# Feed-forward products by a seven-product block scheme, with sums of operands formed on the vector engines

### What is the reference?

```python
q, k, v = split(layernorm(x) @ Wqkv + bqkv)
a = softmax(q @ k.T / sqrt(256)) @ v @ Wo + bo
x = x + layernorm(a)                              # x1
n = layernorm(x)
h = silu(n @ W_gate.T) * (n @ W_up.T)             # 2048 x 2752
y = h @ W_down.T
out = x + layernorm(y)
```

### Which lines change?

The feed-forward stage works in two passes of 1,024 tokens (two blocks of 512) in place of four blocks. Two chunks of hidden columns by two halves of C, against two token blocks by two halves of C, form a 2x2 block product. It is done with seven block products of 12 matmuls, from sums and differences of the operands. Sums of the activations (S1 to S4) are made once for each pass, sums of the gate and up weights (TT1 to TT4) for each pair on GpSimd, and those of the down weights once, during attention, stored to DRAM. Products that share a partial sum continue in the same PSUM bank; ScalarE copies the shared partial out in between and VectorE adds it later.

```diff
+            def product(P_, p, j):
+                ...
+                if j == 2:
+                    pe.wait_ge(e1_done, gp + 1)
+                if j == 3:
+                    pe.wait_ge(e5_done, gp + 1)
+                if j == 4:
+                    pe.wait_ge(u2_done, gp + 1)
+                if j == 6:
+                    pe.wait_ge(c22_done, gp + 1)
+                pe.wait_ge(w_low, n + 1)
+                for c in range(KH):
+                    mm = three(pe, ps[:, 4 * (p % 2) + BANK_OF[j], :], lambda h: slots[:, n % SLOTS, h, cols(c)],
+                               lambda h: xc[XC_OF[j]][:, h, c, :], j in (0, 1, 5) and c == 0, c == KH - 1, j != 5)
+                mm.then_inc(slot_used, 1)
+            def gates(P_):
+                for p in range(PAIRS):          # 21 pairs, PRODS = 7, KH = 4
+                    for j in range(PRODS):
+                        product(P_, p, j)
```

with `XC_OF = (A11, S1, S2, S4, S3, A12, A22)` and `BANK_OF = (0, 1, 0, 1, 0, 2, 0)`. On the other engines:

```diff
 GpSimd, per pair
+                pool.tensor_tensor(tt[:, TT1, :], w_raw[:, raw + Q12, :], w_raw[:, raw + Q11, :], ALU.subtract)
+                pool.tensor_tensor(tt[:, TT2, :], w_raw[:, raw + Q22, :], tt[:, TT1, :], ALU.subtract)
+                pool.tensor_tensor(tt[:, TT3, :], w_raw[:, raw + Q22, :], w_raw[:, raw + Q12, :], ALU.subtract)
+                pool.tensor_tensor(tt[:, TT4, :], w_raw[:, raw + Q21, :], tt[:, TT2, :], ALU.subtract)
 ScalarE, after products 0, 1 and 2, and the high part of each of the seven weight blocks (seven products ahead)
+                act.copy((e1, e5, u2)[j][:], ps[:, 4 * (p % 2) + BANK_OF[j], :]).then_inc(
+                    (e1_done, e5_done, u2_done)[j], 1)
+                act.copy(slots[:, n % SLOTS, HIGH, :], source(n)).then_inc(w_high, 1)
 VectorE, after products 3, 4 and 5, and the low part of each weight block
+                    dve.tensor_tensor(dst, bank, u2[:], ALU.add).then_inc(c12_done, 1)
+                    dve.tensor_tensor(dst, bank, e5[:], ALU.add).then_inc(c22_done, 1)
+                    dve.tensor_tensor(dst, bank, e1[:], ALU.add).then_inc(c11_done, 1)
+                    low(slots[:, n % SLOTS, LOW, :], source(n), slots[:, n % SLOTS, HIGH, :]).then_inc(w_low, 1)
```

The hidden values no longer stay in SBUF: GpSimd makes their four sums for each pair of chunks, seven blocks of 256 KB are stored to DRAM (`hsp_dram`), and the output is computed in 7 products of 11 steps, each step loading a hidden and a weight block of 256 KB into a ring of four raw pairs:

```diff
+                sp.dma_start(w_raw[:, tile, :], hsp_dram[P_, i, k, :, :]).then_inc(d_loaded[s % 4], 16)
+                sp.dma_start(w_raw[:, tile + 1, :], part).then_inc(d_loaded[s % 4], 16)
 TensorE
+                for i in range(PRODS):
+                    for k in range(KP):          # 11
+                        n = step_alloc(P_, i * KP + k)
+                        pe.wait_ge(w_low, n + 2)
+                        for b in range(TPB):     # 4
+                            mm = three(pe, ps[:, (4 if i % 2 == 0 else 0) + b, :],
+                                       lambda h: slots[:, n % SLOTS, h, cols(b)],
+                                       lambda h: slots[:, (n + 1) % SLOTS, h, :],
+                                       k == 0 and i in (0, 1, 5), k == KP - 1, i != 5)
```

```diff
+            for t in range(2, TILES):            # GpSimd, unrolled in place of a loop
+                if 3 <= t < TILES - 1:
+                    rstd(norm_l, t - 3, 0)
+                if t - 2 < KP:
+                    down_sums(t - 2)             # four differences of 128x512
 VectorE, in tile t
+                    row_stats(norm_l, 0, x1_tile)
+                    moments(norm_l, 0)
+                    dve.tensor_scalar(x1n[:, u % 2, :], x1_tile[:], ...)
```

After the last matmul of the kernel, all four token tiles of the last block go through statistics and normalisation, one after another, VectorE first and then the residual sum on GpSimd:

```diff
+            for i in range(TPB):
+                y_stats(1, 1, i)
+                if i > 0:
+                    y_norm(1, 1, i - 1)
+                y_moments(1, 1, i)
+            y_norm(1, 1, TPB - 1)
```

More of the change, by code:

```diff
@@ L43, with pair_alloc, step_alloc, is_gate @@
 HIGH, LOW = 0, 1
-assert 2 * REST == P and FULL == CPI * DOWN + 1 and ITEMS % 2 == 0
+KH = KC // 2
+PASSES = 2
+PAIRS = FULL
+MIXED = PAIRS - 1
+KP = UPS // 2
+PRODS = 7
+STEPS = PRODS * KP
+SLOTS = 7
+RESTS = 3
+PER = RESTS + PRODS * PAIRS + 2 * STEPS
+SHORT = UPS + DOWN
+LNT = TILES - TPB
+A11, A12, A22, S1, S2, S3, S4 = range(7)
+Q11, Q21, Q12, Q22 = range(4)
+TT1, TT3, TT2, TT4 = range(4)
+HA11, HS1, HS2, HS4, HS3, HA12, HA22, HA21 = range(8)
+YC11, YC12, YC21, YC22 = range(4)
+def pair_alloc(P_, p, j):
+    return P_ * PER + RESTS + PRODS * p + j
+def step_alloc(P_, s):
+    return P_ * PER + RESTS + PRODS * PAIRS + 2 * s
+def is_gate(p):
+    return p % 2 == 0 and p < MIXED
+def is_up(p):
+    return p % 2 == 1
+def pair_buffer(p):
+    return (p + 1) % 2
+def pair_loads(P_, p):
+    return 32 * (P_ * ((PAIRS + 1) // 2) + (p + 1) // 2 + 1) if p % 2 else 32 * (P_ * ((PAIRS + 1) // 2) + p // 2 + 1)
+def rest_loads(P_):
+    return 32 * (P_ * ((PAIRS + 1) // 2) + 1)
+def t_count(P_, p, rank):
+    return P_ * (1 + 4 * PAIRS) + (1 if p else 0) + 4 * p + rank
+def rest_t_count(P_):
+    return P_ * (1 + 4 * PAIRS) + 5
+def step_loads(P_, s):
+    return 32 * (P_ * len(range(s % 4, STEPS, 4)) + s // 4 + 1)
+def silu_count(P_, p, rank):
+    return P_ * 42 + 2 * p + rank
+def h_count(P_, p, rank):
+    n = PAIRS // 2
+    return P_ * (3 * n + 2) + (3 * (p // 2) if p < MIXED else 3 * n) + rank
+def pair_k(p):
+    return KP - 1 if p == MIXED else (p - 1) // 2
 def transformer_block(nc, x, xt, wqkv, bqk, bv, wo, bo, wffn, out):
@@ L83, in transformer_block @@
     o_t = at("o_t", 108, [2, KD, P], F32R)
[L85 to L93, removed]
+    xc = [at(f"xc{i}", 16 * i, [2, KH, BLOCK], F32R) for i in range(7)]
+    xc_raw = [at(f"xc_raw{i}", 16 * i + 8, [KH, BLOCK]) for i in range(7)]
+    s4_raw = at("s4_raw", 128, [KH, BLOCK])
+    x1n_tall = at("x1n_tall", 96, [TPB, C])
+    res_all = at("res_all", 0, [2, TPB, C])
+    y_all = at("y_all", 112, [4, TPB, BANK])
+    e1 = at("e1", 112, [BLOCK])
+    u2 = at("u2", 114, [BLOCK])
+    e5 = at("e5", 116, [BLOCK])
+    gs = at("gs", 118, [4, BLOCK])
+    hs = at("hs", 128, [8, BLOCK])
+    x1n = at("x1n", 128, [2, C])
+    res = at("res", 144, [2, C])
+    h_rest = at("h_rest", 144, [2, BLOCK])
+    xt_tile = at("xt_tile", 148, [KC, P])
+    tt = at("tt", 152, [4, BLOCK])
+    w_raw = at("w_raw", 160, [8, BLOCK])
+    slots = at("slots", 176, [SLOTS, 2, BLOCK], F32R)
     ident = at("ident", 204, [P])
@@ L180, in cols @@
+    res_loaded = [sem("res_loaded0"), sem("res_loaded1")]
+    yn_done, y_summed, out_stored = sem("yn_done"), sem("y_summed"), sem("out_stored")
     def cols(i, width=P):
         return bass.ds(i * width, width) if type(i) is not int else slice(i * width, (i + 1) * width)
[L184 to L188, removed]
@@ L198, in transformer_block, with three, pair_source @@
[L198 to L199 removed]
+    def three(pe, dst, stat, mov, first, last, reread=False):
+        pe.matmul(dst, stat(HIGH), mov(HIGH), start=first, stop=False, skip_group_check=reread)
+        pe.matmul(dst, stat(HIGH), mov(LOW), start=False, stop=False, skip_group_check=reread)
+        return pe.matmul(dst, stat(LOW), mov(HIGH), start=False, stop=last, skip_group_check=reread)
+    def pair_source(p, j):
+        raw = 4 * pair_buffer(p)
+        return (w_raw[:, raw + Q11, :], tt[:, TT1, :], tt[:, TT2, :], w_raw[:, raw + Q22, :],
+                tt[:, TT3, :], w_raw[:, raw + Q21, :], tt[:, TT4, :])[j]
@@ new lines, in rest_source, with step_source, source, piece @@
+    def rest_source(j):
+        return w_raw[:, (Q11, Q21, Q12)[j], :]
+    def step_source(s, which):
+        return w_raw[:, 2 * (s % 4) + which, :]
+    def source(n):
+        r = n % PER
+        if r < RESTS:
+            return rest_source(r)
+        r -= RESTS
+        if r < PRODS * PAIRS:
+            return pair_source(r // PRODS, r % PRODS)
+        r -= PRODS * PAIRS
+        return step_source(r // 2, r % 2)
+    def piece(tile, h, part=None):
+        if part is None:
+            return tile[:, 2 * h:2 * h + 2, :]
+        return tile[:, part, 2 * h:2 * h + 2, :]
@@ L332, in down @@
[L332 to L356, removed]
+            def quarters(item, start):
+                return wffn[item, :, start:start + 2 * BLOCK].rearrange("p (q n) -> p q n", q=2)
@@ L359, in _ @@
+            gates(1)
+            downs(1)
+            for T in range(2):
+                for i in range(TPB):
+                    store_out(1, T, i)
+            sp.wait_ge(out_stored, 16 * TILES)
         @block.gpsimd
@@ new lines, in sum_s4 @@
+            def sum_s4(P_, h):
+                if h == 0:
+                    pool.wait_ge(xc_loaded[S4], 16 * P_ + 16)
+                pool.wait_ge(s2_done, 2 * P_ + h + 1)
+                pool.tensor_tensor(piece(raw_of(P_, S4), h), piece(raw_of(P_, S4), h), piece(raw_of(P_, S2), h),
+                                   ALU.subtract).then_inc(s4_done, 1)
+            rstd(norm_a, TILES - 2, 0)
+            sum_x1(TILES - 2)
+            for h in range(2):
+                sum_s3(0, h)
+            for h in range(2):
+                sum_s4(0, h)
@@ new lines, in gates @@
+            def gates(P_):
+                for p in range(PAIRS):
+                    if p + 1 < PAIRS:
```

(236 more changed lines are left out.)

994 lines of the change are left out of this document (609 added, 385 removed).

### What did one profiled run look like?

How to read it: one execution, slowest core, us unless ns; L and a number is a source line. 1 busy time by engine, 2 the same in 40 slices (tenths; PEclk the granted TensorE clock), 3 DMA queues, 4 the chain that set the end, 5 groups by cost and what they waited for, 6 DMA issues and landing times.

```text
span 1848.4 us, 22492 instructions
## 1 busy us (share of the span) xinstructions
PE 1819.5 (98%) x8408; PEld 1511.6 (82%) x8408; DVE 835.0 (45%) x1205; ACT 481.2 (26%) x725; POOL 162.8 (9%) x184
## 2 busy tenths in 40 slices
PE   7999999999999999999999999999999999999997
PEld 5788888888888888888888888888888888888886
DVE  7865766685333442244344423444343234433323
ACT  3233433342222222222222222222222122222221
POOL 4420211221000000011000000110000001000001
PEclk9999999999999999999999999999999999999999
DMA  6311111142222323323324224332232323323231
GB/s 264 114 68 58 45 68 68 68 159 103 101 103 91 136 80 123 128 102 113 125 91 153 74 102 158 114 113 92 110 138 70 146 99 132 113 110 119 98 123 48
DMA packets 36026, 199.73 MB, mean 108 GB/s; under 512 B 4896, under 2 KB 5024, under 8 KB 18848
## 3 DMA queue, kind: packets, MB, share of 16 engines
q1 hardware_dynamic: 36000, 199.39, 29.7%
HBM read 182.59 MB, written 16.79 MB: 108 GB/s over the span
## 4 chain that ended last, share of the span: by engine, by line
PE 95%; DVE 2%; DMA 1%; issue 0%; POOL 0%; ACT 0%; SPq 0%; DVEq 0%; POOLq 0%; ACTq 0%
PE ps L186 29%; PE ps L188 29%; PE ps L187 28%; PE ps L1223 3%; PE ps L1116 2%; PE ps L1224 2%; PE ps L1168 1%; PE ps L1361 1%; PE ps L1169 1%; DVE norm_x_stats L663 0%; DMA x_tile<-x 0%; DMA norm_rows<-stats_dram 0%; DVE xt_f L705 0%; DVE x1n_t L682 0%; ACT xn_t L463 0%
## 5 line engine op out<-in xcount | busy, mean ns | idle before, releaser
L682 DVE TENSOR_TENSOR w_sb<-w_raw,w_sb 128x1024 fp32r<-128x1024 f32 x260 | 309.6, 1230 | 828.3 <-ACT w_sb L521 733.3
L186 PE MATMUL ps<-x1n_t,w_sb 128*128 128x512 f32 x1376 | 535.5, 389 | 0.2 <-DVE x1n_t L682 0.2
L188 PE MATMUL ps<-x1n_t,w_sb 128*128 128x512 f32 x1376 | 535.3, 389 | 0.0
L187 PE MATMUL ps<-x1n_t,w_sb 128*128 128x512 f32 x1376 | 535.3, 389 | 0.0
L521 ACT CAST w_sb<-w_raw 128x1024 fp32r<-128x1024 f32 x248 | 248.2, 1050 | 941.1 <-PE ps L188 909.6
L186 PEld LDWEIGHTS ps<-x1n_t,w_sb 128*128 128x128 f32 x1376 | 258.3, 188 | 54.0 <-issue 0.6
L187 PEld LDWEIGHTS ps<-x1n_t,w_sb 128*128 128x128 f32 x1376 | 258.3, 188 | 53.7
L188 PEld LDWEIGHTS ps<-x1n_t,w_sb 128*128 128x128 f32 x1376 | 258.3, 188 | 53.6
L186 PE MATMUL ps<-w_sb,h_t 128*128 128x512 f32 x672 | 262.6, 391 | 0.0
L188 PE MATMUL ps<-w_sb,h_t 128*128 128x512 f32 x672 | 261.6, 389 | 0.0
L187 PE MATMUL ps<-w_sb,h_t 128*128 128x512 f32 x672 | 261.4, 389 | 0.0
(11 more groups left out here) (117 smaller groups left out, 1703.0 us busy)
## 6 DMA issues: line engine op xcount, KB each, us to landing
w_raw<-wffn SPq DMA_DIRECT2D x124, 1024.0 KB, 4.8
t_tile<-x_dram SPq DMA_DIRECT2D x32, 512.0 KB, 6.5
x_res<-x SPq DMA_DIRECT2D x16, 512.0 KB, 3.3
x_dram<-x_tile SPq DMA_DIRECT2D x16, 512.0 KB, 2.7
out<-y_tile SPq DMA_DIRECT2D x15, 512.0 KB, 2.9
xt_f<-xt SPq DMA_DIRECT2D x6, 1024.0 KB, 8.8
w_raw<-wffn SPq DMA_DIRECT2D x12, 512.0 KB, 3.7
x_rows<-x SPq DMA_DIRECT2D x2, 2048.0 KB, 14.5
```

What stands on the lines that cost most here:

```text
L186: pe.matmul(dst, stat(HIGH), mov(HIGH), start=first, stop=False)
L187: pe.matmul(dst, stat(HIGH), mov(LOW), start=False, stop=False)
L188: return pe.matmul(dst, stat(LOW), mov(HIGH), start=False, stop=last)
L682: return dve.tensor_tensor(dst, src, high.bitcast(F32), ALU.subtract)
```

### What were the times without the change?

| | before |
|---|---|
| time, median of 3 runs | 1849.88 us |
| span of the profiled execution | 1848.4 us |
| TensorE busy | 1819.5 us (98%), 8,408 matmuls |
| VectorE busy | 835.0 us (45%) |
| ScalarE busy | 481.2 us (26%) |
| GpSimd busy | 162.8 us (9%) |
| moved by DMA | 199.73 MB, 108 GB/s over the span, queue 29.7% |
| chain that ended last | TensorE 95%, VectorE 2%, DMA 1% |

### Faster or slower?

Run time went down by 4.0%.

| | before | after |
|---|---|---|
| time, median | 1850.20 us (4 runs) | 1776.95 us (4 runs, 1773.63 to 1779.24) |
| ratio, 95% interval | | 0.9601 (0.9587 to 0.9614) |
| span of the profiled execution | 1848.4 us | 1777.4 us |
| TensorE busy, matmuls | 1819.5 us, 8,408 | 1674.1 us, 7,672 |
| TensorE not busy | 28.9 us | 103.3 us |

The kernel is 4.0% faster; 1712 us had been forecast, with a range from 1693 to 1752. The 736 matmuls are gone, exactly, but TensorE's idle time grew by 74.4 us and its busy time fell by 145.4 us, less than 736 matmuls take.

The account below looks back on a forecast made before the run. TensorE was taken to bound the feed-forward stage, so the number of matmuls counts. The sum was 1850 - 165 + 5 + 10 + 3 + 9 = 1712 us, with a range from 1693 to 1752.

Parts of the forecast that it names:

- TensorE sets the feed-forward stage, and matmuls count: Feed-forward stage: TensorE is busy throughout, so the number of matmuls counts; 736 fewer at 0.224 us save 165 us.
- the other engines fit within the stage: Feed-forward stage: VectorE some 8 us and ScalarE 7 us per pair out of 18.8; copies and loads have time.
- the strongest way to a slower kernel: Output steps: 256 KB loads one after another make 154 steps last 5.8 us, adding 477 us; slower overall had chance 0.05.
- the attention and the entry of the first pass give back 5 + 10 us: Attention: VectorE's 2.4 us more per tile of 16 costs 5 us; first pass: splitting and summing activations, about 10 us waiting.
- the second entry gives back 3 us: Entry of the second pass: splitting and summing its activations costs 3 us of waiting.
- the transposes only move: Feed-forward stage: the transposes change place only, with no cost counted in the sum.
- the end grows by 9 us: After the last matmul: four tiles normalised and summed behind it, so 10 us grows to about 19, 9 us more.

### Why the forecast had the right sign and too large a gain

**The main cause.** The change saves 736 matmuls of 0.2265 us, 166.7 us, and gets 71 us of that in the profile. The rest is given back, nearly all of it at the boundaries of the new stages: 74.4 us more of TensorE idle time, and 21.3 us of busy time by the lower clock, most of it behind those waits. So 1776.95 us were measured where 1712 us had been forecast.

**That TensorE sets the feed-forward stage, and matmuls count: right.** The forecast had 165 us for the 736 matmuls. In the changed kernel 540 us hold 2,384 matmuls without idle time.

**That the other engines fit within the stage: right.** Without the copies of partial sums and TensorE's waits for them, the stretch from the fourth product to the last matmul shrank by 2.3 of 1260.5 us. Output steps of two 256 KB loads, landing in 2.8 to 3.1 us, never held TensorE, so what the forecast named as the strongest way to a slower kernel, loads one after another at a price of 477 us, did not come.

**That the attention and the entry of the first pass give back 5 + 10 us: wrong, the term that failed most.** 34.1 us more idle time stands there. The attention tiles before 375 us gave nothing back. The forecast had counted VectorE's work, 2.4 us more for each attention tile and 2.5 us for each split of a block of activations, and put down 15 us of waiting; it did not follow the order of the queues.

The first waits stand in the last attention tiles: 3.2 and 2.3 us ahead of transposes and 7.0 us ahead of the last tile's product of probabilities and values. In the chain of waits, the sums of the first pair's weights wait for a load, and the small GpSimd step that attention's normalisation needs stands behind them; further on, splits of weights and activations stand on VectorE ahead of attention's own split:

```profile
372.96 7.77 DMA w_raw<-wffn
380.80 1.31 POOL tt L695
...
386.20 0.56 POOL norm_a_rstd L625
...
426.82 4.56 DVE slots L1140 x4
431.38 2.27 DVE xc L1140 x2
```

These 12.5 us stayed within half a microsecond in every run, as none took this work away; their cause is read from the chain and not tested.

Then come 2.85, 8.85 and 10.25 us: ahead of the third and the fourth product of the shared rest chunk, and of the first pass's fourth product. Two things are known to lengthen the queues there:

- VectorE and GpSimd slow each other down. VectorE's timeline in the entry, sums of 128x1024, alone and while GpSimd sums:

```profile
449.32 2.35 DVE L1347 TENSOR_TENSOR xc_raw<-xc_raw,xc_raw 128x1024 f32<-128x1024 f32 x2
...
459.08 4.54 DVE L1352 TENSOR_TENSOR xc_raw<-xc_raw,xc_raw 128x1024 f32<-128x1024 f32 x2 [1.54 <-POOL xc_raw L732]
463.54 8.92 DVE L1140 TENSOR_TENSOR xc<-xc_raw,xc 128x1024 fp32r<-128x1024 f32 x4
```

  2.35 us for two against 4.54, and a split of a block 4.5 us in place of 2.3. How much of the waits is this slowing, and how much the mere length of the queues, no run tells apart. With the four sums reduced to one column the kernel took 1769.4 us, 7.5 us less; with five of the low parts left out as well and the store earlier, 1760.4 us, 16.5 us less.
- A buffer is shared: the block S4 takes the place of the last attention tile's rows, so its split waits for their store, as the chain of waits ahead of the fourth product shows:

```profile
483.48 6.39 DMA x_dram<-x_tile
489.94 1.05 ACT xc L975
491.02 2.37 DVE xc L1140 x2
```

  With the store and the vector work behind it moved ahead, the 10.25 us wait fell to 6.6 us and the stretch by 2.8 us; VectorE's queue was the next limit.

With the sums and five low parts left out and the store earlier, the stretch from the last tile's product of probabilities and values to the fourth product took 46.1 us in place of 58.9, where its matmuls at full clock would need about 30 us (an estimate: 108 matmuls at 0.2265 us and 16 attention pairs at 0.35 us). The rest was a wait of 3.6 us behind a load of activations, one of 6.2 us behind another load and VectorE's splits, and slow matmuls.

**That the second entry gives back 3 us: wrong.** 17.6 us of idle time. The 3 us held no chain of loads. Leaving out the residual rows of one block, and so the chain of loads and sums through one buffer ahead of the next weight sums, with that block's stores held back too, took the kernel to 1760.3 us, 16.6 us less, of which the profiles show 13.4 us, all from that stretch on.

**That the transposes only move: wrong for the last block.** Its rows are normalised late and come back by a load that lands in 10.3 us after its buffer is free; TensorE stood 8.9 us. With the transposes three steps later the load was late by 0.55 us only, but waits for evictions of the PSUM banks came in its place, for 6.8 us of waits in all; the kernel stayed at 1777.2 us.

**That the end grows by 9 us: nearly.** It grew by 12.9 us, to 23.0. Three of VectorE's normalisations of 0.54 us took 1.7 to 1.8 us beside GpSimd's sums there; no run tested this.

**The clock: missing from the sum.** The forecast priced idle time as idle time alone. In the profile 21.3 us came on top of 74.4 us. Where the residual rows were left out and the long wait of the second entry went with them, the granted clock there rose from 0.93 to 1.00, and 9.5 us less idle time made the execution 13.4 us shorter.

The sum with the terms of the profiles: 1850 - 167 + 34 + 9 + 18 + 13 + 21 + 1 (the start of the program) = 1779 us; the execution profiled took 1779.2 us.

### What carries over to other kernels?

Where a change removes matmuls from a stage that TensorE fills, price the steady part by its rate and then walk through each boundary of the new stages, queue by queue in program order: first use of new operands, buffers that change hands, the last tiles of the old stage. Add the slow matmuls behind the long waits. Then check which vector operations there run beside GpSimd, as here they lasted two to three times as long as in a quiet stretch, and test a move by what waits behind it, since a wait that is moved may only change its name.

### What did the runs show of the hardware?

VectorE and GpSimd disturb each other, and not only in sums of two operands. In the tail a normalisation of 128x1024, one tensor operand, took 0.80 us in a quiet moment and 2.84 us when it started while GpSimd summed (VectorE's timeline):

```profile
1743.93 0.80 DVE L1563 TENSOR_SCALAR y_all<-y_all,norm_y_moments,norm_y_rstd 128x1024 f32<-128x1024 f32 x1
...
1753.37 2.84 DVE L1563 TENSOR_SCALAR y_all<-y_all,norm_y_moments,norm_y_rstd 128x1024 f32<-128x1024 f32 x1 [0.71 <-POOL norm_y_rstd L625]
```

With 512 columns it took 0.54 us in a quiet moment and 1.70 us beside a sum, both from SBUF; from a PSUM source it stayed at 0.79 to 0.81 us beside the sums. GpSimd's own sum of 128x1024 took 2.34 to 2.40 us, and 3.38 us where splits ran on VectorE. (The Trainium skill, "SBUF — State Buffer", section "SBUF: two separate sides", describes a port pair that the two engines share as an exclusive lock, held for a whole instruction; VectorE contends for it with operations in a two-port mode, and with two SBUF inputs against a GpSimd operation that reads SBUF. The trace fits: the added 2.04 us is near the 2.3 us of one GpSimd sum, and the PSUM source is spared. In which mode the normalisation ran, the trace does not show.)
